# A two-layer graph and expert network on one core: the one-hots of every second group in the open part of a sum, made on ScalarE instead of VectorE

## The chip, the cores and the metric

The kernel runs on one core of one Trainium2 chip. The metric is the device time of one execution in microseconds, as the median of several runs. The kernel before takes 5286.41 us.

## What is computed

The graph has 6250 nodes of 256 features and 106250 edges, sorted by target node. Four blocks follow one another, each added to its input:

```python
x = x + segment_sum(edge_weight[:, None] * layernorm(x)[src'], dst')   # as _L0_gnn_ref: row=src, col=dst
x = x + experts(layernorm(x))        # top 2 of 8 experts, gelu
x = x + two_gcn_convs(layernorm(x))  # gather by src, sum by dst, twice
x = x + ffn_on_selected(layernorm(x))
```

In the first block the sum goes by *source* while the edges are sorted by target, so it can't be read off in order:

```python
msgs = values[:, None] * x[col]          # col = dst, values = edge_weight
out = jax.ops.segment_sum(msgs, row, num_segments=N_NODES)   # row = src
```

## The kernel before

The change is in this first block. Nodes lie in 49 tiles of 128. The kernel goes over the edges in 880 items; for each it makes 128 messages (a one-hot product on TensorE, scaled on ScalarE in line 721) and scatters them to DRAM (GpSimd, line 591) into places that are sorted by source. Each message row carries 256 values, a one and its source.

The *sum by source* then reads the sorted rows back. It works in **groups of four blocks** of 128 rows (the program calls such a group a quad, q = 0 to 256; a *pair* of blocks adds into one tile of 128 nodes). For a group:

- `quad_loads` (line 391): two transfers of 258 KB bring the four blocks into one of four buffers, QG[q % 4]. They first wait until the products of group q-4, which had this buffer, are done (`s_mm`, line 396). Even groups are issued by SyncE (line 458), odd ones by ScalarE (line 726).
- `s_relative` (line 1178, VectorE): source numbers less the first number of the tile, RELQ.
- `s_onehots` (line 1185, VectorE): a 128x512 comparison of IOTA with RELQ gives four one-hot matrices, in SOH, which has room for two groups.
- `sorted_sum` (line 1647, TensorE): four products of one-hots and rows, two into one PSUM bank and two into another. In fp32 each is two matmul instructions. Each product counts `s_mm` up by one.
- `s_add` (line 1194, VectorE): each of the two banks is added into the node accumulators. The address comes from registers, loaded for four additions at once (line 1206, in even groups).

VectorE's order is that of `s_quad` (line 1202): for group q the one-hots of q+1, the first addition of q, the subtraction of q+2, the second addition of q. The order on every engine is that in which the program is written.

The first 115 groups (EARLY) are summed while messages are still being made. Groups 115 to 256 come when all messages have landed and nothing else is left to do: the *open part*. After its last addition the whole second block starts (lines 1331, 639, 465 wait for it).

Later, in the two convolutions, ScalarE makes one-hots in another way (`target_hots`, line 786): |IOTA - target| by an Abs for each 128x128 block (line 792), then 1 - that, cut at zero, by one Relu over four blocks (line 802).

```python
for q in range(EARLY, NQ):          # ScalarE, line 724
    if q % 2 == 1:
        quad_loads(act, ACT_, q, 1)
```

Of the kernel before, what the change touches and what calls it, by code (L numbers as in the profile page):

```python
# [14 lines left out]
P = 128  # L15
ALU = mybir.AluOpType
ACT = mybir.ActivationFunctionType
# [36 lines left out]
def gnn_program(nc, x, src, dst, edge_weight, Wr, br, ln_g, ln_b, W1, b1, W2, b2,  # L54
                gW1, gb1, gW2, gb2, gamma, beta, fwr, fbr, fw1, fb1, fw2, fb2, out):
    N, D = x.shape
    E = src.shape[0]
    NE, H = W1.shape[0], W1.shape[2]
    T = -(-N // P)
# [7 lines left out]
    NI = -(-(NBLK + T - 1) // U) * U  # L67
# [20 lines left out]
    NQ = sum(QUADS)  # L88
# [12 lines left out]
    with ExitStack() as ctx:  # L101
# [94 lines left out]
        OHT = ta[:, 0:8 * P].rearrange("p (s n) -> p s n", n=P)  # L196
        ROWB = ta[:, 8 * P:16 * P].bitcast(BF16).rearrange("p (k n) -> p k n", k=2)
        RANKS = ta[:, 16 * P:16 * P + 8 * T].rearrange("p (j t) -> p j t", t=T)
        SOH = ta[:, 16 * P + 8 * T:24 * P + 8 * T].rearrange("p (s n) -> p s n", n=P)
        RD = ta[:, 24 * P:24 * P + NIT * P // 2].bitcast(BF16).rearrange("p (k j) -> p k j", j=P)  # L200
        MIXT = tables[:, 5 * NIP + NPR + 16:5 * NIP + NPR + 16 + 8 * T].rearrange("p (j t) -> p j t", t=T)
        assert 24 * P + NIT * P // 2 <= NE * KC * H - T * (D + 1) and 24 * P + 8 * T <= NE * KC * H - T * (D + 1)
# [3 lines left out]
        at = T * D + 3 * P + (NIT + 1) * NB4  # L206
        BLKF, BLKT = reg_b[0:1, at:at + NIP], reg_b[0:1, at + NIP:at + 2 * NIP].bitcast(I32)
        assert at + 2 * NIP <= NE * HC * D
        SROW = ta[:, 8 * P:8 * P + NIT * P].bitcast(I32).rearrange("p (k j) -> p k j", j=P)
        SROWF = ta[:, 0:NIT * P].rearrange("p (k j) -> p k j", j=P)  # L210
        BSRC = tables[:, 3 * NIP:4 * NIP].bitcast(I32)
# [81 lines left out]
        def z(name):  # L293
            if name not in sems:
                sems[name] = ctx.enter_context(nc.semaphore(name))
            return sems[name]
# [45 lines left out]
        def quads_by(n):  # L342

            return min(QUADS[0], max(0, n + 1 - SUM_AT) * RATE // 2)
        EARLY = quads_by(NB8 - 1)

        def sum_bank(pr):
            return 5 + pr % 3 if pr < 2 * EARLY else pr % 8

# [33 lines left out]
        def per_column(a_, n):  # L383
            return a_.rearrange("p (o d) -> p o d", o=1).to_broadcast([P, n, a_.shape[1]])
# [6 lines left out]
        def quad_loads(eng, which, q0, n):  # L391

            v = table_offsets(which, ROW_SB[:, 2 * q0:2 * (q0 + n)], BASE2 // P + NBB - 1)
            for q in range(q0, q0 + n):
                if q >= 4:
                    eng.wait_ge(z("s_mm"), 4 * (q - 3))
                for k in range(2):
                    eng.dma_start(QG[q % 4][:, 2 * k:2 * k + 2, :],
                                  msgs[bass.ds(v[2 * (q - q0) + k] * P, 2 * P), :].rearrange("(p s) w -> p s w", s=2)
                                  ).then_inc(z(f"sorted_in{q % 4}"), 16)  # L400

        @block.sync
        def _(sp):
# [114 lines left out]
                sp.dma_start(nodes(conv2_t, c), XR[:, c % 2, :, :]).then_inc(z(f"rows_out{c % 2}"), 16)  # L518

            relays("p2")  # L520
            sp.wait_ge(z("p2_add"), NI)
            sp.dma_start(fw1s[:, :, :], fw1.rearrange("(c p) h -> p c h", p=P)).then_inc(z("fw_in"), 16)
            sp.dma_start(fw2s[:, :, :], fw2.rearrange("(c p) d -> p c d", p=P)).then_inc(z("fw_in"), 16)

# [154 lines left out]
        def _(act):  # L679
# [41 lines left out]
                a.activation(G[:, u, 0:D], ps[i % 3][:, 0:D], ACT.Copy, scale=WT[:, i:i + 1]).then_inc(z("m_row"), 1)  # L721
            landed(act, NI)
            act.wait_ge(z("table_set"), 2)
            for q in range(EARLY, NQ):
                if q % 2 == 1:
                    quad_loads(act, ACT_, q, 1)

            def inv_root(tag, y):
                act.wait_ge(z(f"{tag}_y"), 1)
# [110 lines left out]
        def _(v):  # L840
# [344 lines left out]
            def s_onehots(q):  # L1185

                v.wait_ge(z("s_rel"), q + 1)
                if q >= 2:
                    v.wait_ge(z("s_mm"), 4 * (q - 1))
                v.tensor_tensor(SOH[:, q % 2 * 4:q % 2 * 4 + 4, :], per_column(IOTA[:], 4),  # L1190
                                in_columns(RELQ[:, q % 4 * 4:q % 4 * 4 + 4], P), ALU.is_equal).then_inc(z("s_oh"), 1)
            offs = [None] * NPR

# [8 lines left out]
            def s_quad(q, end):  # L1202

                if q % 2 == 0 or q == EARLY:
                    n = min(4 - 2 * (q % 2), NPR - 2 * q)
                    offs[2 * q:2 * q + n] = table_offsets(DVE_, ROW_SA[:, 2 * q:2 * q + n], (T - 1) * (D + 1))
                if q + 1 < end:
                    s_onehots(q + 1)
                s_add(2 * q)
                if q + 2 < end:  # L1210
                    s_relative(q + 2)
                s_add(2 * q + 1)
# [105 lines left out]

            def item_sums(tag):

                v.memset(GC[:, :, D:D + 1], 1.0).then_inc(z(f"{tag}_one"), 1)
                for i in range(NI):
                    if i % 4 == 0:
                        offs = table_offsets(DVE_, ROW_D[:, i:i + 4], (T - 1) * (D + 1))
                    v.wait_ge(z(f"{tag}_mm"), i + 1)
                    if i:
                        v.wait_ge(z(f"{tag}_add"), i)
                    acc = ACCf[:, bass.ds(offs[i % 4], D + 1)]
                    v.tensor_tensor(acc, acc, ps[i % 8][:, 0:D + 1], ALU.add).then_inc(z(f"{tag}_add"), 1)  # L1329

            v.wait_ge(z("s_add"), NPR)
            step(v.tensor_scalar(DI, XACC[:, :, D], 1.0, None, ALU.max))
# [109 lines left out]
                v.wait_ge(*rows_out(k, 1))  # L1442
            v.engine_nop().then_inc(z("conv_ready"), 1)
            item_sums("p1")
            v.wait_ge(z("p1_add"), NI)
            step(v.tensor_scalar(RM, ACC[:, :, D], 1.0, None, ALU.max))  # L1446
            inv_root("di", DI, RM)

# [12 lines left out]
            v.wait_ge(z("acc2_zero"), 1)  # L1461
            v.engine_nop().then_inc(z("conv_ready"), 1)  # L1462
            item_sums("p2")
            v.wait_ge(z("p2_add"), NI)

            for t in range(T):
                product("c2", 1, t, ACC[:, t, 0:D], GB2B).then_inc(z("lin2"), 1)
# [97 lines left out]
        def _(pe):  # L1565
# [80 lines left out]

            def sorted_sum(q):

                pe.wait_ge(z("s_oh"), q + 1)
                pe.wait_ge(z(f"sorted_in{q % 4}"), 32 * (q // 4 + 1))  # L1650
                for pr in (2 * q, 2 * q + 1):
                    before = bank_user(pr)
                    if before is not None:
                        pe.wait_ge(z("s_add"), before + 1)
                    for k in range(2):
                        b_ = 2 * (pr % 2) + k
                        pe.matmul(ps[sum_bank(pr)][:, 0:D + 1], SOH[:, q % 2 * 4 + b_, :], QG[q % 4][:, b_, 0:D + 1],  # L1657
                                  start=(k == 0), stop=(k == 1)).then_inc(z("s_mm"), 1)

            ranks(0)  # L1660
# [107 lines left out]

            def item_products(tag):

                pe.wait_ge(z(f"{tag}_one"), 1)
                def places(i):
                    return (pe.value_load(ROW_N[:, i // 4:i // 4 + 1], min_val=1, max_val=NBLK),
                            table_offsets(PE_, ROW_C[:, i:i + 4], (UC - 1) * (D + 1)))
                after = places(0)
                for i in range(NI):
                    if i % 4 == 0:
                        need, offs = after
                        pe.wait_ge(z(f"{tag}_landed"), need)
                    if i % 4 == 1 and i + 3 < NI:  # L1780
                        after = places(i + 3)
                    pe.wait_ge(z("conv_oh"), CONV[tag] * NI + i + 1)
                    if i >= 8:
                        pe.wait_ge(z(f"{tag}_add"), i - 7)
                    pe.matmul(ps[i % 8][:, 0:D + 1], OHP[:, i % OHR, :], GCf[:, bass.ds(offs[i % 4], D + 1)],  # L1785
                              start=True, stop=True).then_inc(z(f"{tag}_mm"), 1)

# [23 lines left out]
            pe.wait_ge(z("conv_ready"), 1)  # L1811
            item_products("p1")
            pe.wait_ge(z("tail_in"), 8 * 16)
            pe.wait_ge(z("p1_add"), NI)
            for t in range(T):
                if t >= 4:
                    pe.wait_ge(z("lin1"), t - 3)
                tile_products("c1", t, D, lambda c: gws[:, 0, c, :], 2 + t % 4, 0)
            pe.wait_ge(z("conv_ready"), 2)
            item_products("p2")  # L1820
            pe.wait_ge(z("p2_add"), NI)
            for t in range(T):
                if t >= 4:
                    pe.wait_ge(z("lin2"), t - 3)
# [39 lines left out]
```

## Time and profile before

| | |
|---|---|
| median of 3 runs | 5286.41 us (5285.71 to 5298.23) |
| profiled execution | 5284.33 us |
| its span | 5282.6 us |
| mean granted TensorE clock | 0.844 of full speed |
| busy, share of the span | PE 71%, DVE 42%, ACT 35%, POOL 56% |

The span goes from the first to the last instruction; the profiled execution's own time is a little longer. The shares are means over stages with different limits, and say little about a stretch of 300 us. What bounds the open part is read from the views of that stretch: the order of time on each engine, and the waits. In the rows, PE is TensorE, PEld its weight loads, DVE VectorE, ACT ScalarE, POOL GpSimd, SP SyncE; an engine's name with q (ACTq) is its queue, which issues transfers. reg_a, reg_b, work, tables and b_rows are the tensors in which the buffers lie.

### The profile page before, as it was taken

Reading aid. Unit: us, or ns where it says so; the run is one execution under the profiler, and the core shown is the slowest. Engines: PE = TensorE matmul, PEld = TensorE weight load, DVE = VectorE, ACT = ScalarE, POOL = GpSimd, SP = SyncE. Lnnn points to the kernel's source line nnn. Section 1 sums busy time; section 2 is a strip of 40 time slices with the busy share of each in tenths; the row PEclk is TensorE's granted clock in tenths of the full one; section 3 lists DMA queues with packets and bytes.
Section 4 is the critical chain, followed back from the end, with each engine's and each line's share of the span. In section 5 each row is a group of like instructions: output and inputs, shape, how many; then the busy total and the mean of one; then the engine's idle time right before and its main releaser. Section 6 shows DMA issues by size and latency. Waiting matters only on the chain.

```text
span 5282.6 us, 63032 instructions
## 1 busy us (share of the span) xinstructions
PE 3752.5 (71%) x14313; PEld 2746.3 (52%) x14313; DVE 2198.0 (42%) x6079; ACT 1828.8 (35%) x4499; POOL 2938.0 (56%) x2860
## 2 busy tenths in 40 slices
PE   0666669986886999999556666665666666667178
PEld 0444447765676688888433333333443433345167
DVE  8543346665775411111333333334433333334831
ACT  5333333332003522222344444443544444443331
POOL 0677777776000133333277777777377777775413
PEclk9888889998995999999777877877877777778579
DMA  2333347776886244444533333333233333332212
GB/s 80 116 124 122 122 137 244 243 243 198 252 253 218 65 109 113 114 108 109 146 107 105 106 105 106 106 105 95 89 105 106 106 105 106 106 105 68 97 22 31
DMA packets 322628, 660.23 MB, mean 125 GB/s; under 512 B 60683, under 2 KB 142923, under 8 KB 322150
## 3 DMA queue, kind: packets, MB, share of 16 engines
q0 software_dynamic: 148960, 365.25, 23.4%
q1 hardware_dynamic: 152870, 253.42, 15.8%
q10 hardware_dynamic: 20448, 37.52, 2.3%
q8 instruction: 142, 2.33, 0.2%
q14 instruction: 208, 1.70, 0.1%
HBM read 488.94 MB, written 174.87 MB: 126 GB/s over the span
## 4 chain that ended last, share of the span: by engine, by line
POOL 30%; issue 11%; PE 6%; DVE 3%; DMA 1%; ACT 1%; SPq 0%; POOLq 0%; DVEq 0%; ACTq 0%
POOL work L630 30%; PE bank L1733 2%; PE bank L1744 2%; PE bank L1705 1%; DMA conv_rows<-work 0%; DVE small L848 0%; DVE work L1487 0%; PE bank L1766 0%; DVE small L1446 0%; DVE work L1521 0%; ACT reg_b L694 0%; SPq L492 0%; DVE work L1453 0%; DMA out_dram<-work,slot_t 0%; ACT work L760 0%
## 5 line engine op out<-in xcount | busy, mean ns | idle before, releaser
L1785 PE MATMUL bank<-work,reg_a 128*128 x3520 | 1332.7, 522 | 824.2 <-SPq L504 404.7
L630 POOL DMA_INDIRECT work<-conv_rows,tables x1662 | 1571.5, 946 | 617.3 <-issue 505.6
L1785 PEld LDWEIGHTS bank<-work,reg_a 128*128 128x128 f32 x3520 | 810.3, 252 | 1346.7 <-issue 1233.0
L1329 DVE TENSOR_TENSOR reg_b<-reg_b,bank 128x257 f32 x1760 | 744.6, 423 | 1336.2 <-PE bank L1785 1224.8
L591 POOL DMA_INDIRECT messages<-work,small x880 | 883.5, 1004 | 292.8 <-issue 187.6
L802 ACT ACTIVATE reg_a<-reg_a,ones 128x512 f32<-128x512 f32 x440 | 317.7, 722 | 1153.7 <-PE bank L1785 1153.7
L1644 PE MATMUL bank<-reg_b,reg_a 128*128 x1760 | 537.8, 445 | 240.5 <-ACT work L721 217.0
L721 ACT ACTIVATE work<-bank,tables 128x256 f32<-128x256 f32 x880 | 383.9, 473 | 788.3 <-DMA messages<-work,small 391.8
L792 ACT ACTIVATE reg_a<-iota,tables 128x128 f32<-128x128 f32 x1760 | 562.4, 391 | 31.3 <-DVEq L1462 12.8
L1644 PEld LDWEIGHTS bank<-reg_b,reg_a 128*128 128x128 f32 x1760 | 345.7, 215 | 382.8 <-issue 343.5
L612 POOL DMA_INDIRECT residual_rows<-work,slot_t x112 | 177.8, 1588 | 478.4 <-DVE work L1308 309.4
L602 POOL DMA_INDIRECT work<-expert_in_rows,slot_t x112 | 111.7, 998 | 523.9 <-DVEq L1270 471.3
L1733 PE MATMUL bank<-work,reg_a 128*128 128x256 f32 x1792 | 397.7, 380 | 2.5 <-DVE work L1290 2.5
L1657 PE MATMUL bank<-reg_b,reg_a 128*128 128x257 f32 x1544 | 368.9, 385 | 27.3 <-DVE reg_a L1190 26.9
L1733 PEld LDWEIGHTS bank<-work,reg_a 128*128 128x128 f32 x1792 | 341.5, 191 | 49.8 <-DVE work L1290 3.1
L1657 PEld LDWEIGHTS bank<-reg_b,reg_a 128*128 128x128 f32 x1544 | 290.3, 191 | 90.0 <-DVE reg_a L1190 49.7
L752 ACT ACTIVATE work<-bank,param_t 128x256 f32<-128x256 f32 x280 | 117.3, 470 | 363.7 <-PE bank L1733 363.6
L752 ACT ACTIVATE tables<-bank,param_t 128x256 f32<-128x256 f32 x272 | 114.1, 470 | 359.3 <-PE bank L1733 359.3
L1200 DVE TENSOR_TENSOR reg_a<-reg_a,bank 128x257 f32 x514 | 215.6, 419 | 47.2 <-PE bank L1657 28.5
L1190 DVE TENSOR_TENSOR reg_a<-iota,tables 128x512 f32<-128x512 f32 x257 | 177.8, 692 | 100.5 <-PE bank L1657 73.4
L1290 DVE TENSOR_SCALAR work<-bank,param_t 128x256 f32<-128x256 f32 x112 | 55.8, 540 | 345.4 <-PE bank L1720 345.4
L1744 PE MATMUL bank<-reg_b,work 128*128 x896 | 198.0, 379 | 0.0
(341 smaller groups left out, 3755.5 us busy)
## 6 DMA issues: line engine op xcount, KB each, us to landing
reg_b<-messages SPq DMA_DIRECT2D x316, 258.0 KB, 3.4
reg_a<-in_L_ffn_W_dram SPq DMA_DIRECT2D x56, 1024.0 KB, 5.4
reg_a<-item_rows SPq DMA_DIRECT2D x110, 256.0 KB
work<-conv_rows,tables POOLq DMA_INDIRECT x1662, 2.7
b_rows<-messages ACTq DMA_DIRECT2D x72, 258.0 KB, 3.0
reg_b<-messages ACTq DMA_DIRECT2D x70, 258.0 KB, 3.0
b_rows<-messages SPq DMA_DIRECT2D x56, 258.0 KB, 3.5
messages<-work,small POOLq DMA_INDIRECT x880, 2.8
```

Of the source, the lines that this page charges most:

```text
L591: g.indirect_dma_start(msgs, bass.IndirectOffsetOnAxis(ap=PIDX[:, i % 32:i % 32 + 1], axis=0), G[:, u, :], None, bounds_check=BASE2 + E2 - ...
L630: g.indirect_dma_start(GC[:, u, 0:D], None, table, bass.IndirectOffsetOnAxis(ap=BSRC[:, b_:b_ + 1], axis=0)).then_inc(z(f"conv_in{u // 4}" ...
L721: a.activation(G[:, u, 0:D], ps[i % 3][:, 0:D], ACT.Copy, scale=WT[:, i:i + 1]).then_inc(z("m_row"), 1)
L752: a.activation(HT[j % 2][:, k, :], ps[1 + k // 2][:, k % 2 * PP:(k % 2 + 1) * PP], gelu, bias=PT[:, bass.ds(col, 1)]).then_inc(z("net_gelu ...
L792: ins = a.activation(DIST[:, k % 8, :], IOTA[:], ACT.Abs, bias=DREL[:, k:k + 1], scale=-1.0)
L802: a.activation(OHP[:, i % OHR:i % OHR + 4, :], DIST[:, i % 8:i % 8 + 4, :], ACT.Relu, scale=-1.0, bias=ONES[:, 0:1]).then_inc(z("conv_oh"), 4)
L1329: v.tensor_tensor(acc, acc, ps[i % 8][:, 0:D + 1], ALU.add).then_inc(z(f"{tag}_add"), 1)
L1644: pe.matmul(ps[i % 3][:, 0:D], OHT[:, i % 8, :], XNf[:, bass.ds(offs[k], D)], start=True, stop=True).then_inc(z("m_mm"), 1)
L1657: pe.matmul(ps[sum_bank(pr)][:, 0:D + 1], SOH[:, q % 2 * 4 + b_, :], QG[q % 4][:, b_, 0:D + 1], start=(k == 0), stop=(k == 1)).then_inc(z( ...
L1733: ins = pe.matmul(ps[1 + k // 2][:, k % 2 * PP:(k % 2 + 1) * PP], w_, XE[:, c, :], start=(c == 0), stop=(c == KC - 1))
L1744: ins = pe.matmul(ps[5 + j % 2][:, h * D:(h + 1) * D], HT[j % 2][:, k, h * P:(h + 1) * P], w_, start=(k == 0), stop=(k == HC - 1))
L1785: pe.matmul(ps[i % 8][:, 0:D + 1], OHP[:, i % OHR, :], GCf[:, bass.ds(offs[i % 4], D + 1)], start=True, stop=True).then_inc(z(f"{tag}_mm"), 1)
```

## The change

In the open part from group 117 on, the one-hots of odd groups are made by ScalarE in the convolutions' way: four Abs into DISTA, one Relu into SOHA, both in a part of `work` that is free by then, each with room for two groups. ScalarE goes on issuing the transfers of odd groups, two groups ahead. VectorE makes those of even groups, into SOHS, which has the place of SOH and now holds two even groups. TensorE waits for a counter of ScalarE's (`s_oh_act`) in odd groups and for VectorE's in even ones. To free counters, those of the two convolutions' additions and ones (`p1_add`, `p2_add`, `p1_one`, `p2_one`) become one each, `conv_add` and `conv_one`, counted on.

```diff
-        SOH = ta[:, 16 * P + 8 * T:24 * P + 8 * T].rearrange("p (s n) -> p s n", n=P)
+        SOHS = ta[:, 16 * P + 8 * T:24 * P + 8 * T].rearrange("p (k s n) -> p k s n", k=2, n=P)
+        SOHA = work[:, 0:8 * P].rearrange("p (k s n) -> p k s n", k=2, n=P)
+        DISTA = work[:, 8 * P:16 * P].rearrange("p (k s n) -> p k s n", k=2, n=P)
...
+        def by_act(q):
+            return q > EARLY + 1 and q % 2 == 1
+        def hots(q):
+            a, k = hots_slot(q)
+            return (SOHA if a else SOHS)[:, k]
+        def hots_made(q):
+            n = sum(1 for k in range(q + 1) if by_act(k) == by_act(q))
+            return z("s_oh_act" if by_act(q) else "s_oh"), n
+        def hots_user(q):
+            return max([k for k in range(q) if hots_slot(k) == hots_slot(q)], default=None)
+        def hots_slot(q):
+            return (by_act(q), q // 2 % 2 if q > EARLY + 1 else q % 2)
...
-            for q in range(EARLY, NQ):
-                if q % 2 == 1:
-                    quad_loads(act, ACT_, q, 1)
+            for ahead in range(EARLY, NQ + 2):
+                if ahead % 2 == 1 and ahead < NQ:
+                    quad_loads(act, ACT_, ahead, 1)
+                q = ahead - 2
+                if q >= EARLY and by_act(q):
+                    k, user = q // 2 % 2, hots_user(q)
+                    act.wait_ge(z("s_rel"), q + 1)
+                    for b_ in range(4):
+                        ins = a.activation(DISTA[:, k, b_, :], IOTA[:], ACT.Abs, bias=RELQ[:, q % 4 * 4 + b_:q % 4 * 4 + b_ + 1],
+                                           scale=-1.0)
+                    ins.then_inc(z("s_dist"), 1)
+                    act.wait_ge(z("s_dist"), hots_made(q)[1])
+                    if user is not None:
+                        act.wait_ge(z("s_mm"), 4 * (user + 1))
+                    a.activation(SOHA[:, k, :, :], DISTA[:, k, :, :], ACT.Relu, scale=-1.0, bias=ONES[:, 0:1]
+                                 ).then_inc(z("s_oh_act"), 1)
...
-                if q >= 2:
-                    v.wait_ge(z("s_mm"), 4 * (q - 1))
-                v.tensor_tensor(SOH[:, q % 2 * 4:q % 2 * 4 + 4, :], per_column(IOTA[:], 4),
+                user = hots_user(q)
+                if user is not None:
+                    v.wait_ge(z("s_mm"), 4 * (user + 1))
+                v.tensor_tensor(hots(q), per_column(IOTA[:], 4),
...
-                if q + 1 < end:
+                if q + 1 < end and not by_act(q + 1):
                     s_onehots(q + 1)
...
-                pe.wait_ge(z("s_oh"), q + 1)
+                pe.wait_ge(*hots_made(q))
...
-                        pe.matmul(ps[sum_bank(pr)][:, 0:D + 1], SOH[:, q % 2 * 4 + b_, :], QG[q % 4][:, b_, 0:D + 1],
+                        pe.matmul(ps[sum_bank(pr)][:, 0:D + 1], hots(q)[:, b_, :], QG[q % 4][:, b_, 0:D + 1],
...
-                    v.tensor_tensor(acc, acc, ps[i % 8][:, 0:D + 1], ALU.add).then_inc(z(f"{tag}_add"), 1)
+                    v.tensor_tensor(acc, acc, ps[i % 8][:, 0:D + 1], ALU.add).then_inc(z("conv_add"), 1)
```

On ScalarE, in the middle of the open part, the queue before holds register loads for the addresses of the rows (L306), the wait on finished products and two transfers for each odd group (L398; the row with `ISA` carries the wait):

```order
L306 TENSOR_LOAD rows
L398 ISA [waits s_mm]
L398 DMA b_rows<-messages 128x516
L398 ISA
L398 DMA b_rows<-messages 128x516
L306 TENSOR_LOAD rows
L398 ISA [waits s_mm]
```

In the changed kernel (its lines L308, L425, L759 and L765) the same place reads:

```order
L308 TENSOR_LOAD rows
L425 ISA [waits s_mm]
L425 DMA reg_b<-messages 128x516
L425 ISA
L425 DMA reg_b<-messages 128x516
L759 ACTIVATE work<-iota,tables 128x128 [waits s_rel]
L759 ACTIVATE work<-iota,tables 128x128 x3
L765 ACTIVATE work<-work,ones 128x512 [waits s_mm,s_dist]
L308 TENSOR_LOAD rows
L425 ISA [waits s_mm]
```

The one-hots of group q stand behind the wait and the transfers of group q+2, and ahead of those of group q+4; 70 groups have such rows.

On VectorE, in the open part, an even group and the odd one after it take these rows before (L306 the registers of four additions, L1190 one-hots, L1200 additions, L1181 a subtraction):

```order
L306 TENSOR_LOAD rows
L1190 TENSOR_TENSOR reg_a<-iota,tables 128x512 [waits s_mm,s_rel]
L1200 ISA [waits s_add,s_mm]
L1200 TENSOR_TENSOR reg_a<-reg_a,bank 128x257
L1181 TENSOR_TENSOR tables<-reg_b,tables 128x4 [waits sorted_in2]
L1200 ISA [waits s_add,s_mm]
L1200 TENSOR_TENSOR reg_a<-reg_a,bank 128x257
L1190 TENSOR_TENSOR reg_a<-iota,tables 128x512 [waits s_mm,s_rel]
L1200 ISA [waits s_add,s_mm]
L1200 TENSOR_TENSOR reg_a<-reg_a,bank 128x257
L1181 TENSOR_TENSOR tables<-b_rows,tables 128x4 [waits sorted_in3]
```

and in the changed kernel (L308, L1231, L1241, L1221):

```order
L308 TENSOR_LOAD rows
L1241 ISA [waits s_add,s_mm]
L1241 TENSOR_TENSOR reg_a<-reg_a,bank 128x257
L1221 TENSOR_TENSOR tables<-reg_b,tables 128x4 [waits sorted_in0]
L1241 ISA [waits s_add,s_mm]
L1241 TENSOR_TENSOR reg_a<-reg_a,bank 128x257
L1231 TENSOR_TENSOR reg_a<-iota,tables 128x512 [waits s_mm,s_rel]
L1241 ISA [waits s_add,s_mm]
L1241 TENSOR_TENSOR reg_a<-reg_a,bank 128x257
L1221 TENSOR_TENSOR tables<-reg_b,tables 128x4 [waits sorted_in1]
```

The one-hots that stood right behind the register loads are gone; those of the next even group stay, and nothing else has moved.

## Rows read from the trace of the kernel before

**Rows 1.** The page: its first line.
```profile
span 5282.6 us, 63032 instructions
```
**Rows 2.** Timeline, additions of groups 115, 117 and 255 (start, us, engine, line, operation).
```profile
1312.30 0.42 DVE L1200 TENSOR_TENSOR reg_a<-reg_a,bank 128x257 f32 x1 [1.22 <-PE bank L1657]
...
1316.74 0.42 DVE L1200 TENSOR_TENSOR reg_a<-reg_a,bank 128x257 f32 x1 [0.31 <-PE bank L1657]
...
1606.37 0.42 DVE L1200 TENSOR_TENSOR reg_a<-reg_a,bank 128x257 f32 x1 [0.30 <-PE bank L1657]
```
**Rows 3.** Timeline of PE, open part; one group is 8 matmul instructions.
```profile
1403.60 2.00 PE L1657 MATMUL bank<-b_rows,reg_a 128*128 128x257 f32 x8 [0.32 <-DVE reg_a L1190]
...
1407.60 3.74 PE L1657 MATMUL bank<-reg_b,reg_a 128*128 128x257 f32 x16 [0.25 <-DVE reg_a L1190]
```
**Rows 4.** Who waited for whom, 1312 to 1608 us: total, times, longest.
```profile
PEld bank L1657 <- DVE reg_a L1190: 60.2, 76, 1.8
DVE reg_a L1190 <- PE bank L1657: 47.6, 70, 1.0
```
**Rows 5.** Timeline of DVE, open part, a little over one pair of groups.
```profile
1402.86 0.69 DVE L1190 TENSOR_TENSOR reg_a<-iota,tables 128x512 f32<-128x512 f32 x1 [0.68 <-PE bank L1657]
1403.46 0.41 DVE L1200 TENSOR_TENSOR reg_a<-reg_a,bank 128x257 f32 x1
1403.80 0.16 DVE L1181 TENSOR_TENSOR tables<-reg_b,tables 128x4 f32<-128x4 f32 x1
1404.08 0.42 DVE L1200 TENSOR_TENSOR reg_a<-reg_a,bank 128x257 f32 x1
1404.54 0.69 DVE L1190 TENSOR_TENSOR reg_a<-iota,tables 128x512 f32<-128x512 f32 x1
...
1406.85 0.69 DVE L1190 TENSOR_TENSOR reg_a<-iota,tables 128x512 f32<-128x512 f32 x1 [0.66 <-PE bank L1657]
```
**Rows 6.** Timeline of ACT at the start of the first convolution.
```profile
2646.05 0.71 ACT L802 ACTIVATE reg_a<-reg_a,ones 128x512 f32<-128x512 f32 x1
2646.78 1.28 ACT L792 ACTIVATE reg_a<-iota,tables 128x128 f32<-128x128 f32 x4
```
**Rows 7.** Timeline of ACT's queue in the open part: a long, a usual and a short one.
```profile
1329.20 1.51 ACTq L398 DMA_DIRECT2D b_rows<-messages  x2
...
1405.78 0.91 ACTq L398 DMA_DIRECT2D b_rows<-messages  x2
...
1409.77 0.84 ACTq L398 DMA_DIRECT2D reg_b<-messages  x2
```
**Rows 8.** Timeline of POOL while messages are scattered.
```profile
1264.45 1.06 POOL L591 DMA_INDIRECT messages<-work,small  x1 [0.30 <-issue]
```
**Rows 9.** DMA issues, 1312 to 1608 us: count, KB each, median us to landing.
```profile
b_rows<-messages ACTq DMA_DIRECT2D x70, 258.0 KB, 3.0
```
**Rows 10.** Three stretches (early sum, open part, convolution): busy us by engine, granted clock.
```profile
core 0: us, PE busy (x) PEld busy (x) DVE busy (x) ACT busy (x) POOL busy (x), PEclk, DMA share, GB/s
1000.00:1200.00 200.00, 178.21 (x837) 139.37 (x836) 132.48 (x351) 67.24 (x152) 154.28 (x150) 0.98 0.77 241
1400.00:1500.00 100.00, 89.35 (x380) 69.42 (x378) 71.92 (x191) 0.00 (x0) 0.00 (x0) 1.00 0.82 251
2700.00:2800.00 100.00, 63.33 (x169) 37.25 (x168) 36.03 (x86) 42.83 (x107) 75.62 (x80) 0.78 0.36 106
```
**Rows 11.** Timeline of PE: a pause in the early sum, two in the convolution.
```profile
1264.80 1.56 PE L1644 MATMUL bank<-reg_b,reg_a 128*128 x6 [1.09 <-DVE reg_a L1094]
...
2710.66 0.70 PE L1785 MATMUL bank<-work,reg_a 128*128 x2 [1.57 <-SPq L504]
2712.57 2.08 PE L1785 MATMUL bank<-work,reg_a 128*128 x6 [1.21 <-DVE reg_b L1329]
```
**Rows 12.** Timeline of PE: the first group of the open part.
```profile
1308.40 3.77 PE L1657 MATMUL bank<-b_rows,reg_a 128*128 128x257 f32 x8 [32.64 <-DVE reg_a L1190]
```

More of the change, by code:

```diff
@@ L520, in _ @@
             relays("p2")
-            sp.wait_ge(z("p2_add"), NI)
+            sp.wait_ge(z("conv_add"), 2 * NI)
             sp.dma_start(fw1s[:, :, :], fw1.rearrange("(c p) h -> p c h", p=P)).then_inc(z("fw_in"), 16)
@@ L1319, in item_sums @@
             def item_sums(tag):
-                v.memset(GC[:, :, D:D + 1], 1.0).then_inc(z(f"{tag}_one"), 1)
+                v.memset(GC[:, :, D:D + 1], 1.0).then_inc(z("conv_one"), 1)
                 for i in range(NI):
@@ L1326, in item_sums @@
                     if i:
-                        v.wait_ge(z(f"{tag}_add"), i)
+                        v.wait_ge(z("conv_add"), CONV[tag] * NI + i)
                     acc = ACCf[:, bass.ds(offs[i % 4], D + 1)]
-                    v.tensor_tensor(acc, acc, ps[i % 8][:, 0:D + 1], ALU.add).then_inc(z(f"{tag}_add"), 1)
+                    v.tensor_tensor(acc, acc, ps[i % 8][:, 0:D + 1], ALU.add).then_inc(z("conv_add"), 1)
             v.wait_ge(z("s_add"), NPR)
@@ L1444, in _ @@
             item_sums("p1")
-            v.wait_ge(z("p1_add"), NI)
+            v.wait_ge(z("conv_add"), NI)
             step(v.tensor_scalar(RM, ACC[:, :, D], 1.0, None, ALU.max))
@@ L1463, in _ @@
             item_sums("p2")
-            v.wait_ge(z("p2_add"), NI)
+            v.wait_ge(z("conv_add"), 2 * NI)
             for t in range(T):
@@ L1769, in item_products @@
             def item_products(tag):
-                pe.wait_ge(z(f"{tag}_one"), 1)
+                pe.wait_ge(z("conv_one"), CONV[tag] + 1)
                 def places(i):
@@ L1783, in item_products @@
                     if i >= 8:
-                        pe.wait_ge(z(f"{tag}_add"), i - 7)
+                        pe.wait_ge(z("conv_add"), CONV[tag] * NI + i - 7)
                     pe.matmul(ps[i % 8][:, 0:D + 1], OHP[:, i % OHR, :], GCf[:, bass.ds(offs[i % 4], D + 1)],
@@ L1813, in _ @@
             pe.wait_ge(z("tail_in"), 8 * 16)
-            pe.wait_ge(z("p1_add"), NI)
+            pe.wait_ge(z("conv_add"), NI)
             for t in range(T):
@@ L1820, in _ @@
             item_products("p2")
-            pe.wait_ge(z("p2_add"), NI)
+            pe.wait_ge(z("conv_add"), 2 * NI)
             for t in range(T):
```

## The prediction

> **What bounds the kernel now.** Only one stretch of the program is touched, so I first find that stretch and what it is worth. The profiled execution took 5284.33 us with a span of 5282.6 us [rows 1]; that is 2.08 us, 0.04%, under the median of the runs, and the sum below is made against 5284.33. The open part of the sum by source, in which nothing but the sum runs, goes from about 1308 to 1609 us; every later stage waits for its last addition, so each microsecond there counts in full at the end.
>
> The steady rhythm comes from the additions on DVE. The second addition of group 117 starts at 1316.74, that of group 255 at 1606.37 [rows 2]. Between them lie 138 groups, 69 pairs of an odd and an even group: 289.63 / 69 = 4.20 us for a pair. TensorE alone would need less: sixteen matmul instructions back to back, two groups, take 3.74 us, and one group that starts after a pause takes 2.00 us [rows 3].
>
> Who makes TensorE wait is in the list of waits: TensorE's weight loads wait 60.2 us for DVE's one-hots, and the one-hots wait 47.6 us in 70 places [rows 4], 0.68 us each. The row names TensorE as their releaser, but in DVE's timeline the one-hots at 1406.85 start 1.25 us after that TensorE group ended at 1405.60 [rows 3, 5]. The program says what really stands there: ahead of the one-hots of every odd group, DVE loads four registers for the addresses of its additions (line 1206). So now DVE's own queue bounds the pair: register loads, two one-hots, four additions, two subtractions. A one-hot costs it 0.60 us from start to start (1402.86 to 1403.46) [rows 5].
>
> **The change, part by part.** *Removed from DVE:* the one-hots of the 70 odd groups 117 to 255. At 0.60 us each this is 42 us of DVE's queue, and they are the ones behind the register loads, for which TensorE waits. This would be the gain if their replacement were ready in time.
>
> *Added to ScalarE:* for each of the 70 groups four ACTIVATEs of 128x128 and one of 128x512. The same two shapes, with the same functions, stand in the later convolution: four of the small ones take 1.28 us, the large one 0.71 us, and an instruction that waits for ScalarE's own previous result starts 0.02 us after it (2646.05 + 0.71 = 2646.76, next start 2646.78) [rows 6]. ScalarE is idle through the open part apart from its transfers, so its share says there is room: 70 x 1.99 = 139 us in 300. But the share is not the question here; the order on its queue is.
>
> *What is queued behind what:* the order of ScalarE's queue shows for each odd group q: a wait on finished matmuls, two transfers for group q+2, the four small ACTIVATEs and the large one for group q. The wait belongs to the transfers: they overwrite the buffer of group q-2, so they are released when TensorE ends group q-2. Before, nothing urgent stood behind that wait. Now the one-hots of group q do, and group q is only two groups further on. This closes a loop: end of q-2, ScalarE, one-hots of q, TensorE does q, end of q. One round of it is a pair, and its length is the sum of its links:
>
> - end of the matmuls to the first transfer on ScalarE's queue: a group starts at 1403.60 and takes 2.00, the transfers start at 1405.78 [rows 3, 7]: 0.18 us
> - two transfers issued: 0.91 us in that row [rows 7]
> - from there to the first ACTIVATE: no row shows a transfer followed by one on ScalarE. From below 0, as the queue is in order; from above 0.30, POOL's pause between two of its DMA issues [rows 8]. I take 0.02, the step between two ScalarE instructions, which is the same engine
> - four small ACTIVATEs 1.28, step 0.02, the large one 0.71 us [rows 6]
> - one-hots to TensorE: DVE's end at 1402.86 + 0.69 = 1403.55 and TensorE starts at 1403.60 [rows 3, 5]: 0.05 us
> - one group on TensorE after a pause, at the full clock: 2.00 us [rows 3]
>
> 0.18 + 0.91 + 0.02 + 1.28 + 0.02 + 0.71 + 0.05 + 2.00 = **5.17 us** for a pair, where it was 4.20. The group of DVE in between (even, q-1) costs nothing: TensorE does it in 3.74 - 2.00 = 1.74 us [rows 3] right after q-2, inside the 3.17 us that ScalarE takes; if ScalarE's stretch were shorter than that group, it would count. Its one-hots on DVE are made while TensorE works on the group before, and DVE's pair (now 3.60 us by its queue) fits in 5.17.
>
> *The transfers themselves:* issued in the same order, at the same release, landing 3.0 us later [rows 9]. They are needed one round after the release, over 4 us later, so they are late less often than now. Subtractions on DVE stay where they were and end before ScalarE needs them. The shared counters of the two convolutions stand for the same events as the separate ones, with no instruction added: zero.
>
> *Sum:* 69 pairs x (5.17 - 4.1975) = 67.1 us. The first link, from group 115 (second addition at 1312.30) to 117 (1316.74), took 4.44 us [rows 2] and becomes 5.17: 0.7 us more. The last group, 256, has its one-hots from DVE and follows at once, as before: zero. Together +67.8 us: 5284.33 + 67.8 = **5352 us**. Less than 0.3% (16 us) could not be told from no change by such a measurement; this is 1.3%.
>
> *Where a rule is weighed.* Two transfers hold ScalarE's queue for 0.84 to 1.51 us [rows 7], once in every round. The Trainium skill, "DMA: Bandwidth & Descriptors", section "Issuing engines are not separate DMA queues", says that starting DMAs on several engines saves only the sequencer's time to start them, which is usually small beside the DMA itself. By that rule one would leave the 0.91 out.
>
> **The rivals.**
>
> *The issue is hidden.* If ScalarE's compute did not stand behind its transfers, the round is 5.17 - 0.91 = 4.26 us and the sum 69 x (4.26 - 4.1975) = 4.3 us: 5289 us, no change. For it: the transfers land without the engine. Against it: the queue's order, and the transfers' rows that fill 0.91 us of that queue. Chance 0.05.
>
> *The loop does not close, and DVE's relief is kept: faster.* The place is ScalarE's wait ahead of the transfers of group q+2. If that wait were met early, ScalarE would make one-hots ahead, and the pair would fall to DVE's queue without the one-hot, 4.20 - 0.60 = 3.60 us: 69 x 0.60 = 41 us, 5243 us. The point that decides: ScalarE's stretch from release to TensorE's start must be under 4.20 - 2.00 = 2.20 us for a gain. The ACTIVATEs alone are 2.01 us, with the two starts 2.24 us, with the transfers 3.17. I see no row for it but the two-group distance being longer than I read. Chance 0.06.
>
> *The clock falls.* In each new round TensorE works some 3.7 us and then stands 3.17 - 1.74 = 1.43 us. In the convolution stretch, with pauses of 1.2 to 1.6 us between bursts of 0.7 to 2.1 us, the granted clock is 0.78; in the early sum, with pauses up to 1.09 us, it is 0.98, and in the open part now 1.00 [rows 10, 11], that is the 2.4 GHz level nearly all the time. A group at the lower level, 1.2 GHz, took 3.77 us when the open part began [rows 12]. With every odd group at that price, the round is 5.17 + 1.77 = 6.94 us: 69 x 2.74 + 2.5 = 192, 5476 us. Bursts of two groups are nearer to the early sum's than to the convolution's. Chance 0.05. [...]
>
> That the change does not do what it says is excluded: in the changed order the 70 one-hots have left DVE and stand on ScalarE.
>
> **How the numbers follow.** Forecast 0.84, hidden issue 0.05, faster 0.06, lower clock 0.05. Bounds of the forecast: with transfers at 0.84 and no step to the ACTIVATE the round is 5.08 us: +61 us, 5346 us. With transfers at 1.51 in every round it is 5.77 us: +110 us, 5394 us; with 0.30 for the step instead, 5.45: +87 us, 5372 us. Most transfers are near 0.9, so I stop at 5388 above; below I allow 5338, some 8 us, for links that overlap by a tenth of a microsecond. Range **5338 to 5388 us**; it leaves out the other cases and little of the forecast. Faster 0.06, within 0.3% 0.05, slower 0.89.
>
> **What would show it.** Right: the open part lasts about 370 us instead of 301; additions of odd groups 5.1 to 5.3 us apart; TensorE's idle time ended by ScalarE's large ACTIVATE, some 1.4 us in each of 70 places; ScalarE's rows in the order transfers, four small, one large; granted clock 1.00. Wrong: ScalarE's large ACTIVATE for group q ending before TensorE ends group q-1, or rounds of 4.3 us with ACTIVATEs starting while transfers are still being issued, or TensorE groups of 3.7 us in the middle of the stretch.

## The result and the profile after

The changed kernel takes 5356.70 us in the median of 6 runs (5354.51 to 5362.76), the kernel before 5286.41 us. The ratio is 1.0132 with a 95% interval of 1.0119 to 1.0145. The profiled execution took 5354.47 us, 70.1 us more than that of before. The forecast was 5352 us.

The page's first line has 278 instructions and 70.2 us of span more than before [rows 1]:

```profile
span 5352.8 us, 63310 instructions
```

The second additions of groups 117 and 255 in the timeline of DVE, as in [rows 2] (start, us, engine, line, operation):

```profile
1320.01 0.42 DVE L1241 TENSOR_TENSOR reg_a<-reg_a,bank 128x257 f32 x1 [0.38 <-PE bank L1698]
...
1678.93 0.42 DVE L1241 TENSOR_TENSOR reg_a<-reg_a,bank 128x257 f32 x1 [0.45 <-PE bank L1698]
```

358.92 us for 69 pairs is 5.20 us a pair, where it was 4.20: +69.3 us. The first link, from group 115 to 117, is 5.15 (4.44 before): +0.7. These 70.0 us are the difference of 70.1. The open part began 2.6 us later here (TensorE's first group at 1310.96 instead of 1308.40 [rows 12]), and the stages behind it gave 2.4 us back.

One round of the new loop, in the timeline (ACTq is ScalarE's queue with the transfers; L759 and L765 are the small and the large ACTIVATE):

```profile
1402.45 2.00 PE L1698 MATMUL bank<-reg_b,work 128*128 128x257 f32 x8 [1.69 <-ACT work L765]
...
1404.29 1.90 PE L1698 MATMUL bank<-reg_b,reg_a 128*128 128x257 f32 x8
...
1404.62 0.84 ACTq L425 DMA_DIRECT2D reg_b<-messages  x2
1405.52 1.28 ACT L759 ACTIVATE work<-iota,tables 128x128 f32<-128x128 f32 x4 [3.12 <-PE bank L1698]
...
1406.83 0.72 ACT L765 ACTIVATE work<-work,ones 128x512 f32<-128x512 f32 x1
1407.60 2.00 PE L1698 MATMUL bank<-b_rows,work 128*128 128x257 f32 x8 [1.41 <-ACT work L765]
```

Read it from the top. An odd group starts on TensorE at 1402.45 and ends at 1404.45. That releases its buffer, and 0.17 us later ScalarE's queue starts the two transfers into it. They take 0.84 us; only behind them come the ACTIVATEs. The large one ends at 1407.55, and TensorE starts the next odd group at 1407.60: 5.15 us after the last. The even group at 1404.29 lies inside, and TensorE stands 1.41 us (1406.19 to 1407.60). The last bracket says what ended that pause: ScalarE's large ACTIVATE.

Who waited for whom, 1312 to 1676 us (total, times, longest). TensorE's waits for DVE's one-hots, which headed this list [rows 4], are gone from it; TensorE now waits for ScalarE:

```profile
ACT work L759 <- PE bank L1698: 251.5, 68, 38.4
DVE reg_a L1241 <- PE bank L1698: 184.3, 209, 2.2
PEld bank L1698 <- ACT work L765: 128.0, 69, 2.6
PE bank L1698 <- ACT work L765: 100.2, 69, 2.2
```

The first line is half of the loop and the last two the other half: ScalarE waits for TensorE in 68 rounds and TensorE for ScalarE in 69. (The first line has the issue of the transfers in it, and its longest wait, 38.4 us, is mostly time before the open part.) Two engines that wait for one another in turn, neither of them busy all the time, are here the sign of a loop of latencies.

The stretch 1400 to 1500 us (us, busy us by engine, granted clock, share and GB/s of the DMA engines), beside its row in [rows 10]:

```profile
1400.00:1500.00 100.00, 71.84 (x308) 56.39 (x306) 46.91 (x136) 38.94 (x99) 0.00 (x0) 1.00 0.66 203
```

TensorE went from 89 to 72 us busy, DVE from 72 to 47, and ScalarE has only 39 us of ACTIVATEs in 100. The clock stayed at 1.00, the 2.4 GHz level.

A few rounds are longer. The longest, 6.76 us, has slow transfers, a longer pause of TensorE and then the only burst at a lower clock after the first groups of the open part (granted 0.66 from 1385 to 1390 us):

```profile
1382.13 1.45 ACTq L425 DMA_DIRECT2D reg_b<-messages  x2
...
1385.72 3.00 PE L1698 MATMUL bank<-b_rows,work 128*128 128x257 f32 x8 [2.02 <-ACT work L765]
```

### The profile page after: what moved, and what is told of

It is laid out like the page before. It is cut to its first block, busy times and chain, and to the rows that moved or that the text cites. A ratio compares the mean times of both kernels' runs of the same rounds, so it can differ in the third digit from the quotient of the medians.

```text
span 5352.8 us, 63310 instructions
## 1 busy us (share of the span) xinstructions
PE 3742.0 (70%) x14313; PEld 2732.2 (51%) x14313; DVE 2153.7 (40%) x6009; ACT 1966.4 (37%) x4849; POOL 2940.6 (55%) x2860
## 4 chain that ended last, share of the span: by engine, by line
POOL 29%; issue 10%; PE 6%; DVE 3%; DMA 1%; ACT 1%; SPq 0%; POOLq 0%; DVEq 0%; ACTq 0%
POOL work L657 29%; PE bank L1774 2%; PE bank L1785 2%; PE bank L1746 1%; DVE small L888 0%; DMA conv_rows<-work 0%; DVE work L1528 0%; PE bank L1807 0%; DVE small L1487 0%; DVE work L1562 0%; ACT reg_b L721 0%; SPq L519 0%; DVE work L1494 0%; ACT work L800 0%; DMA out_dram<-work,slot_t 0%
## 5 line engine op out<-in xcount | busy, mean ns | idle before, releaser
L1685 PEld LDWEIGHTS bank<-reg_b,reg_a 128*128 128x128 f32 x1760 | 340.6, 212 | 389.5 <-issue 352.2
L1698 PE MATMUL bank<-reg_b,reg_a 128*128 128x257 f32 x1264 | 304.4, 384 | 11.8 <-DVE reg_a L1231 11.8
L1241 DVE TENSOR_TENSOR reg_a<-reg_a,bank 128x257 f32 x514 | 216.7, 422 | 224.6 <-PE bank L1698 206.4
L1698 PEld LDWEIGHTS bank<-reg_b,reg_a 128*128 128x128 f32 x1264 | 241.4, 192 | 53.2 <-DVE reg_a L1231 18.1
L1785 PE MATMUL bank<-reg_b,tables 128*128 x896 | 198.0, 379 | 0.0
```

The source lines that it names most:

```text
L1685: pe.matmul(ps[i % 3][:, 0:D], OHT[:, i % 8, :], XNf[:, bass.ds(offs[k], D)], start=True, stop=True).then_inc(z("m_mm"), 1)
L1698: pe.matmul(ps[sum_bank(pr)][:, 0:D + 1], hots(q)[:, b_, :], QG[q % 4][:, b_, 0:D + 1], start=(k == 0), stop=(k == 1)).then_inc(z("s_mm"), 1)
L1785: ins = pe.matmul(ps[5 + j % 2][:, h * D:(h + 1) * D], HT[j % 2][:, k, h * P:(h + 1) * P], w_, start=(k == 0), stop=(k == HC - 1))
```

## The experiments

The theory: a pair of groups is one round of the loop "buffer released, transfers issued on ScalarE, ACTIVATEs, TensorE's group", and the release of a buffer two groups back closes it. The main rival: ScalarE is too slow for this work, or its ACTIVATEs disturb the others. Pairs are worked out from the additions of groups 117 and 255, as above. Each ratio is to the kernel before on the same chip, whose median was 5293.61 us in the first four runs, 5300.52 in the next four and 5296.21 in the last two.

**Four more ACTIVATEs on the loop.**

```diff
+        MORE = work[:, 16 * P:24 * P].rearrange("p (k s n) -> p k s n", k=2, n=P)
...
                     act.wait_ge(z("s_rel"), q + 1)
+                    for b_ in range(4):
+                        a.activation(MORE[:, k, b_, :], IOTA[:], ACT.Abs, bias=RELQ[:, q % 4 * 4 + b_:q % 4 * 4 + b_ + 1],
+                                     scale=-1.0)
                     for b_ in range(4):
```

> Edit to the changed kernel: ScalarE makes the four 128x128 ACTIVATEs of each odd group twice (once into spare room), 280 more. Theory (one round of the loop release, transfers, ACTIVATEs, TensorE's group is a pair, 5.20 us in the mean): four more starts at 0.292 us each lie on the loop, +1.17 us a pair, 70 pairs: +82 us, 5437 us (5430 to 5445). Rival (ScalarE has room and the time is lost elsewhere, on VectorE's queue or to the transfers): within 10 us of the changed kernel's 5357.

Measured: 5471.22 us, ratio 1.0334 (1.0317 to 1.0351), 177.6 us over before, where the change itself is 70.3 us over it: 107 us more. That is 25 us over the 82 expected, and the time lies above the expected range. The timeline of TensorE shows where the rest comes from:

```profile
1401.07 2.00 PE L1702 MATMUL bank<-reg_b,work 128*128 128x257 f32 x8 [2.86 <-ACT work L769]
1402.91 1.90 PE L1702 MATMUL bank<-reg_b,reg_a 128*128 128x257 f32 x8
1407.39 2.00 PE L1702 MATMUL bank<-b_rows,work 128*128 128x257 f32 x8 [2.58 <-ACT work L769]
...
1413.71 3.64 PE L1702 MATMUL bank<-reg_b,work 128*128 128x257 f32 x8 [2.58 <-ACT work L769]
1417.18 1.90 PE L1702 MATMUL bank<-reg_b,reg_a 128*128 128x257 f32 x8
1421.66 2.00 PE L1702 MATMUL bank<-b_rows,work 128*128 128x257 f32 x8 [2.58 <-ACT work L769]
```

The round is 6.32 us (1401.07 to 1407.39, and again to 1413.71): 5.15 + 1.17, to the hundredth what the theory says. But the pause is now 2.58 us, and after some of them the group takes 3.64 instead of 2.00 us, which makes that round 7.95. 22 of the 69 rounds are of this kind, 7.84 to 7.95 us long, about every third. The windows give the clock over 270 us of this stretch:

```profile
1330.00:1600.00 270.00, 166.28 (x632) 129.64 (x632) 96.66 (x277) 126.40 (x360) 0.00 (x0) 0.92 0.52 157
```

With the granted clock at 0.92 the mean pair is 6.80 us. So the loop theory stands, and the rival of the falling clock, which the change itself met in one round, comes true in a third of the rounds once the pause grows by 1.17 us.

**SyncE issues all transfers.**

```diff
-                if ahead % 2 == 1 and ahead < NQ:
-                    quad_loads(act, ACT_, ahead, 1)
...
             for q in range(EARLY, NQ):
-                if q % 2 == 0:
-                    quad_loads(sp, SP_, q, 1)
+                quad_loads(sp, SP_, q, 1)
```

> Edit to the changed kernel: SyncE issues all row transfers of the open part, ScalarE only makes one-hots. Theory: the release and the 0.9 us of issue leave ScalarE's queue, the one-hots of q start when VectorE's subtraction for q is done, and the next bound is the transfers' own round with four buffers: release of q-4, issue and landing about 3.9 us, subtraction 0.2, ACTIVATEs 2.03, TensorE 2.05, some 8.2 us for two pairs, 4.1 a pair: about 5280 us (5262 to 5295). Rival 1 (ScalarE's ACTIVATEs are the bound, whoever issues): 5.2 us a pair stays, 5350 or more. Rival 2 (VectorE's shorter queue is all that is left): 3.6 us a pair, about 5243.

Measured: 5294.37 us, ratio 1.0004 (0.9995 to 1.0014), pair 4.26 us, a little over the 4.1 expected and far from both rivals. All the loss is gone with the transfers taken off ScalarE's queue, though its ACTIVATEs are the same. What bounds it next, from the waits (1320 to 1600 us):

```profile
ACT work L756 <- DVE tables L1218: 145.4, 65, 3.3
...
DVE tables L1218 <- DMA reg_b<-messages: 22.9, 44, 1.4
DVE tables L1218 <- DMA b_rows<-messages: 9.1, 17, 0.9
```

ScalarE now waits for VectorE's subtraction, and that one in 61 places for rows that have not landed. That fits the transfers' own round; with eight buffers (below) these waits are gone and the pair is 3.90.

**One-hots ahead of the transfers on ScalarE's queue.**

```diff
-                if ahead % 2 == 1 and ahead < NQ:
-                    quad_loads(act, ACT_, ahead, 1)
                 q = ahead - 2
...
                     a.activation(SOHA[:, k, :, :], DISTA[:, k, :, :], ACT.Relu, scale=-1.0, bias=ONES[:, 0:1]
                                  ).then_inc(z("s_oh_act"), 1)
+                if ahead % 2 == 1 and ahead < NQ:
+                    quad_loads(act, ACT_, ahead, 1)
```

> Edit to the changed kernel: on ScalarE's queue the one-hots of q stand ahead of the transfers of q+2 instead of behind them. Theory: the release no longer stands ahead of the one-hots, but a longer loop closes through the transfers: landing of q, subtraction 0.2, ACTIVATEs 2.03, issue about 0.65 to the second transfer, landing 3.0: some 5.9 us a pair, 69 x 0.7 = +48 us, about 5405 us (5390 to 5425). Rival (only what stands ahead of the one-hots on the queue counts): the pair falls to 3.6 to 4.2 us, 5243 to 5286.

Measured: 5428.74 us, ratio 1.0253 (1.0236 to 1.0270), pair 6.20 us: slower than the change itself, as the theory says, and 0.3 us a pair more than its sum. The timeline shows the longer loop, from transfer to transfer, in one of the longer rounds (6.82 us):

```profile
1402.31 0.84 ACTq L425 DMA_DIRECT2D b_rows<-messages  x2
...
1406.96 0.17 DVE L1221 TENSOR_TENSOR tables<-b_rows,tables 128x4 f32<-128x4 f32 x1 [2.84 <-DMA b_rows<-messages]
...
1407.16 1.28 ACT L757 ACTIVATE work<-iota,tables 128x128 f32<-128x128 f32 x4 [4.79 <-DVE tables L1221]
...
1408.47 0.72 ACT L763 ACTIVATE work<-work,ones 128x512 f32<-128x512 f32 x1
...
1409.13 0.84 ACTq L425 DMA_DIRECT2D reg_b<-messages  x2
...
1409.25 2.83 PE L1698 MATMUL bank<-b_rows,work 128*128 128x257 f32 x8 [3.08 <-ACT work L763]
```

The rows needed by the subtraction at 1406.96 were asked for at 1402.31, and the next transfers go out only at 1409.13, behind the ACTIVATEs. A group after a pause of 3.08 us took 2.83: the clock has a part in it here too (granted 0.88 from 1330 to 1600 us). The rounds scatter from 4.98 to 8.67 us, and how much of the 0.3 us is the clock's was not separated. So the run shows that a longer loop costs more, not that the sum of its links is right.

**ScalarE makes the even groups' one-hots.** Its queue holds the same work; only the released buffer is one group further back.

```diff
-            return q > EARLY + 1 and q % 2 == 1
+            return q > EARLY + 1 and q % 2 == 0
...
-                q = ahead - 2
+                q = ahead - 1
```

> Edit to the changed kernel: ScalarE makes the one-hots of the 70 even groups 118 to 256 and VectorE those of the odd ones; ScalarE still issues the transfers of the odd groups, so its queue holds the same work. The transfers ahead of the one-hots of q are now those of q+1, released by the end of q-3 instead of q-2. Theory (the distance to the release decides): the loop through ScalarE is one group longer and no bound, the transfers' round of 8.2 to 8.5 us for two pairs is next: 4.1 to 4.3 us a pair, about 5285 us (5275 to 5300). Rival (the amount of work on ScalarE decides): 5.2 us a pair as in the changed kernel, about 5355.

Measured: 5302.82 us, ratio 1.0016 (1.0007 to 1.0026), mean pair 4.41 us, 0.1 over the 4.1 to 4.3 expected; before took 5293.61 us on this chip, 7 us more than where the expected time was worked out. The same ACTIVATEs and the same transfers on the same queue cost 9 us instead of 70. Where the last 0.1 us of the pair comes from was not followed. The rival of ScalarE's amount of work falls here.

**Eight row buffers.** The wait is still in the program, but on a buffer six groups back. The four new buffers lie in a part of `work` that the messages no longer need, and four counters that are done by then count their transfers.

```diff
+        QG += [work[:, 16 * P + k * QW:16 * P + (k + 1) * QW] for k in range(4)]
+        def row_slot(q):
+            return q % 4 if q < EARLY else q % 8
...
-                if q >= 4:
-                    eng.wait_ge(z("s_mm"), 4 * (q - 3))
+                if row_user(q) is not None:
+                    eng.wait_ge(z("s_mm"), 4 * (row_user(q) + 1))
```

> Edit to the changed kernel: the open part has eight row buffers instead of four (four more in a free part of work), so transfers of q+2 wait for the end of q-6 instead of q-2; everything else, ScalarE's queue order and its transfers too, stays. Theory (the release of the buffer two groups back closes the loop): the loop opens, ScalarE runs ahead (its queue holds about 3.1 us a pair), and the pair falls to TensorE's 3.5 or VectorE's 3.6 us: 69 x (4.2 - 3.6) = 41 us under the kernel before, ratio 0.992 (0.989 to 0.995). Rival 1 (ScalarE's work beside its transfers is too slow): 5.2 us a pair, ratio 1.013. Rival 2 (the transfers' bandwidth or other contention takes over): 4.0 to 4.3 us a pair, ratio 0.997 to 1.002.

Measured: 5279.05 us, ratio 0.9962 (0.9948 to 0.9976). The loop opened: the loss is gone, and the kernel is 0.4% under before. This gain is that of the buffers, as the kernel before with eight buffers has it too (below, 0.9966). The mean pair is 3.98 us and most are 3.89, not 3.6. The timeline says why:

```profile
1400.71 0.15 DVE L1237 TENSOR_TENSOR tables<-work,tables 128x4 f32<-128x4 f32 x1
...
1400.90 1.28 ACT L775 ACTIVATE work<-iota,tables 128x128 f32<-128x128 f32 x4 [1.85 <-DVE tables L1237]
...
1402.21 0.72 ACT L781 ACTIVATE work<-work,ones 128x512 f32<-128x512 f32 x1
...
1402.99 2.00 PE L1714 MATMUL bank<-work 128*128 128x257 f32 x8
...
1404.26 0.42 DVE L1257 TENSOR_TENSOR reg_a<-reg_a,bank 128x257 f32 x1 [0.19 <-PE bank L1714]
1404.60 0.15 DVE L1237 TENSOR_TENSOR tables<-reg_b,tables 128x4 f32<-128x4 f32 x1
```

This is a second loop. VectorE's subtraction for group q stands behind its first addition of group q-2, which needs the first half of q-2 on TensorE. From subtraction to subtraction: 1404.60 - 1400.71 = 3.89 us.

**Eight buffers, SyncE issues all transfers** (the two edits together).

> Edit to the changed kernel: eight row buffers, and SyncE issues all row transfers. Theory: with the release far back, ScalarE's 0.9 us of issue no longer stands on any loop, so this is equal to the kernel with eight buffers and ScalarE's transfers within 8 us, ratio to before 0.992 (0.989 to 0.995). Rival (issue on ScalarE costs by itself): it is faster than that one by 10 us or more. Against the run with four buffers and SyncE's transfers (4.26 us a pair) it tells what the transfers' round cost: 0.6 us a pair.

Measured: 5274.90 us, ratio 0.9951 (0.9934 to 0.9968), pair 3.90 us. It is 4 us from the run with ScalarE's transfers, as expected; its ratio missed 0.992 by the same second loop. Against the 4.26 us with four buffers, the transfers' round cost 0.36 us a pair and not the 0.6 expected. ScalarE's issue costs next to nothing when the release ahead of it came long before.

**The kernel before with eight buffers.**

> Edit to the kernel before: eight row buffers alone, VectorE makes all one-hots. Theory (VectorE's queue, register loads and one-hots included, bounded the pair at 4.0 us, late transfers added 0.2): the pair falls from 4.20 to 4.0 us, -14 us, ratio 0.997 (0.996 to 0.999). Rival (four buffers were the bound before, and moving the one-hots is worth nothing): 3.6 us a pair, ratio 0.992, like the kernel with eight buffers and ScalarE's one-hots.

Measured: 5282.08 us, ratio 0.9966 (0.9954 to 0.9979), pair 3.99 us. So of the 4.20 us of before, 0.2 were transfers that came late with four buffers. The 4.0 are not VectorE's queue alone, as the theory has it, but a loop as well, through TensorE and VectorE (timeline, then a line of the waits from 1325 to 1595 us):

```profile
1441.81 3.74 PE L1673 MATMUL bank<-reg_b,reg_a 128*128 128x257 f32 x16 [0.23 <-DVE reg_a L1206]
...
1443.95 0.42 DVE L1216 TENSOR_TENSOR reg_a<-reg_a,bank 128x257 f32 x1 [0.24 <-PE bank L1673]
...
1445.03 0.69 DVE L1206 TENSOR_TENSOR reg_a<-iota,tables 128x512 f32<-128x512 f32 x1 [0.66 <-PE bank L1673]
...
1445.78 2.00 PE L1673 MATMUL bank<-b_rows,reg_a 128*128 128x257 f32 x8 [0.23 <-DVE reg_a L1206]
```

```profile
DVE reg_a L1216 <- PE bank L1673: 15.3, 65, 0.2
```

TensorE starts an odd group at 1441.81 and needs some 2.00 us for it. The second addition of that group waits for its end (65 such waits in the stretch), behind the addition come the register loads (the 0.66 us in the bracket of 1445.03) and then the one-hots of the next odd group, and TensorE starts that at 1445.78: 3.97 us. The kernel before has the same step in [rows 3], from 1403.60 to 1407.60. Without the wait VectorE's queue would be only about 0.1 us shorter, an estimate from the 0.24 us in the bracket and the 0.12 us from the subtraction to the addition where nothing is waited for (1442.16 to 1442.28).

The rival's 3.6 us is refuted, but what it says of the one-hots holds so far: with eight buffers on both sides, 5279.05 and 5282.08 us, moving them is worth nothing that these runs can tell.

**Only the shared counters.**

```diff
...
-                    v.tensor_tensor(acc, acc, ps[i % 8][:, 0:D + 1], ALU.add).then_inc(z(f"{tag}_add"), 1)
+                    v.tensor_tensor(acc, acc, ps[i % 8][:, 0:D + 1], ALU.add).then_inc(z("conv_add"), 1)
...
```

> Edit to the kernel before: only the counters of the two convolutions are shared, the sum is as before. Both theories: no change, ratio 0.998 to 1.002; if it differed, part of the 70 us would lie in the convolutions and not in the open part.

Measured: 5298.35 us, ratio 0.9998 (0.9989 to 1.0008). Nothing of the 70 us lies there, to the 6 us that this interval leaves.

**The second loop opened as well.** VectorE subtracts four groups ahead, and ScalarE's transfers go four groups ahead of its one-hots; eight buffers as before.

```diff
-                if q + 2 < end:
-                    s_relative(q + 2)
+                for k in ((q + 2,) if q < EARLY else (q + 2, q + 3) if q == EARLY else (q + 3, q + 4) if q == EARLY + 1 else (q + 4,)):
+                    if k < end:
+                        s_relative(k)
...
-                q = ahead - 2
+                q = ahead - 4
```

> Eight row buffers as in the run before, and VectorE's subtraction for group q+4 (instead of q+2) stands between the two additions of q; ScalarE's transfers run four groups ahead of its one-hots. Theory (in the run with eight buffers the pair of 3.88 us is again a round of one loop: VectorE's subtraction in the middle of q-2, ScalarE's ACTIVATEs 2.2 us, TensorE's first half of q): that loop opens too, and the pair falls to TensorE's 3.45 to 3.5 us: 0.7 us a pair under the kernel before, ratio 0.991 (0.988 to 0.994). Rival (3.88 is set by the transfers' bandwidth, 266 GB/s there, or by contention): it stays at 3.8 to 3.9 us, ratio 0.995 to 0.997.

Measured: 5243.26 us, ratio 0.9900 (0.9883 to 0.9917), pair 3.49 us. This beats both kernels. The kernel before with the subtractions four ahead was not run; its loop of 4.0 us, shown above, has no subtraction in it. The stretch 1320 to 1550 us of this run:

```profile
1320.00:1550.00 230.00, 230.00 (x1057) 199.36 (x1056) 155.06 (x463) 132.01 (x330) 0.00 (x0) 1.00 0.95 305
```

TensorE is busy in all 230 us, and the DMA engines at 0.95 with 305 GB/s: with both that full, there is little left in this stretch for this way of summing. The run with eight buffers alone had them at 0.84, so the transfers were not its bound.

**The same with SyncE's transfers.**

> The same with SyncE issuing all row transfers. Theory: equal to the other within 8 us, as no loop holds ScalarE's issue any more; ratio to before 0.991 (0.988 to 0.994). Rival: ScalarE's issue costs by itself, and this one is faster by 10 us or more.

Measured: 5245.80 us, ratio 0.9902 (0.9886 to 0.9919), pair 3.49 us: 2.5 us from the one above, no difference.

## Why the prediction held, and where steps of it missed

- *The loop and its length.* The sum was 5.17 us; the round in the trace is 5.15 and the mean over 69 pairs 5.20, as a few rounds are longer, one of them by 1.6 us (slow transfers, then the lower clock). Its links: release to transfers 0.17 (0.18 predicted), issue 0.84 (0.91), to the first ACTIVATE 0.06 (0.02, the link without a row), 1.28, step 0.03 (0.02), 0.72 (0.71), to TensorE 0.05, TensorE 2.00. That this is the cause is shown by adding to one link (+1.17 us a round), by moving the release one group back with the work unchanged (+9 us instead of +70), and by more buffers (ratio 0.9962).
- *The sum.* +67.8 us predicted, 70.1 measured in the profiled executions, 70.0 of it in the open part; the counters cost nothing that their run could tell.
- *The rule on issuing engines.* By the Trainium skill, "DMA: Bandwidth & Descriptors", section "Issuing engines are not separate DMA queues", the issue would have been left out. Here the 0.84 us stood in every round. The runs agree with the rule where the release ahead of the ACTIVATEs came long before: with eight buffers it makes no difference of more than some 4 us who issues (5279 and 5275, 5243 and 5246 us).
- *The hidden issue as a rival.* Its price, 4.26 us a pair, is what the run with SyncE's transfers measured, but by chance: the release left that queue too, and the 4.26 is the transfers' own round, with the waits for landing shown above.
- *The falling clock.* At pauses of 1.41 us it did not happen: granted 1.00. It did once in the change, after a pause of 2.02 us, and in 22 of 69 rounds at pauses of 2.58 us (granted 0.92). The prediction priced it in every round; no run met it in every round. The Trainium skill, "TensorE: Matmul & The Clock Gate", section "HAM oscillation — how this bites in real kernels", tells of a kernel that works for less time than it waits for its supplier and then restarts slowly each time. In the change TensorE works 3.74 us and waits 1.41, so it is not that case; the run with four more ACTIVATEs restarts slowly in every third round though it, too, works longer (3.74) than it waits (2.58).
- *Where steps missed.* I put the whole 4.20 us of before on VectorE's queue. 0.2 of it was late transfers, and 4.0 the loop through TensorE's odd group, its second addition, the register loads and the next odd one-hots, by the estimate above about 0.1 us longer than the queue. The price of the faster rival, 3.60 us once the wait is met early, was wrong too: I had taken 0.60 off the 4.20 as if a queue were the bound. With that wait out of the way the pair was 3.89, as a second loop through the subtraction stood behind the first, and with both open 3.49, below what I had as VectorE's time. I had read the order of VectorE's queue for its length and not for who waits for it. None of this entered the sum of the forecast but the 4.20, which was measured.

## What to carry to other kernels

When work moves to an idle engine, look at what its queue already waits for: a wait that cost nothing there (a buffer's release ahead of a transfer) becomes a link of a loop as soon as something urgent stands behind it. Write down each loop, from an event through all engines back to the same event, and compare its length over the number of groups it spans with the time of the busiest engine; the longest one sets the rhythm, and a longer distance (more buffers, an earlier subtraction) opens it, until the next loop shows. And give the kernel before the same help before you credit the change: eight buffers alone were worth 0.3% there, as much as with the one-hots moved.

## What was not expected of the hardware

The same two-group burst of TensorE kept its full clock with pauses of 1.41 us and lost it in part with pauses of 2.58 us (granted 1.00 and 0.92), in 22 of 69 rounds; a group that met the lower level took 3.64 instead of 2.00 us, so a link of 1.17 us more cost 1.60 us in the mean (6.80 against 5.20).
